# First layer's state products on another engine, and the order of one load and of the K transposes, in an eight-core hybrid network kernel

### Which function is being tuned?

```python
def attn_a(x, Wq, Wk, Wv):                       # first layer; x is layer-normed, (8, 2048, 1024)
    Q, K, V = x @ Wq, x @ Wk, x @ Wv
    m = einsum('btd,bt->td', K, V.sum(-1))
    s = scan(lambda s, mt: 0.96875 * s + mt, m[1:])
    S = concatenate([s[:1], s]).reshape(-1, T).T
    return S * Q
x = x + attn_a(layernorm(x))
x = x + ffn(layernorm(x))        # router dot per token, the better half of the tokens through W1, gelu, W2
x = x + attn_b(layernorm(x))     # ema scan of v, delta-rule scan, then gate/up/down products
x = x + ffn(layernorm(x))
```

### What was edited?

In the first layer, GpSimd instead of DVE multiplies the states of chunks 0 to 5 into `x_tok`; DVE keeps the products of chunks 6 and 7. A product of chunk c starts when the scan of c has ended and, from chunk 2 on, when the dots of chunk c-2 have been taken. The dots are taken two chunks behind the scan instead of one. The statistics of the last tile go from DVE to ACT. In the MLP, the load of the second router row is issued ahead of that of the down weights instead of behind it. In the delta rule, a row's transpose of K comes last among the row's side tiles instead of first.

```diff
+NPOOL = 6
...
-            for i in range(NT - 2):
+            def state_product(c, side):
+                tt = c + side * (NT // 2)
+                sc = s_fm[:, (c % 2) * T:(c % 2 + 1) * T]
+                g.tensor_tensor(out=x_tok[:, tt * D:(tt + 1) * D], in0=x_tok[:, tt * D:(tt + 1) * D],
+                                in1=sc[:, side::2], op=ALU.mult).then_inc(sem('a_prod'), 1)
+
+            def add_x(i):
                 c, side = divmod(i, 2)
                 tt = c + side * (NT // 2)
                 g.wait_ge(sem('a_prod'), at('a_prod', i + 1))
...
+            for c in range(ND - 1):
+                if c < NPOOL:
+                    g.wait_ge(sem('a_s0'), at('a_s0', c + 1))
+                    if c >= 2:
+                        g.wait_ge(sem('a_dots'), at('a_dots', c - 1))
+                    state_product(c, 0)
+                    state_product(c, 1)
+                add_x(2 * c)
+                add_x(2 * c + 1)
...
-            for i in range(NT - 1):
+            for i in range(NT):
...
-                if i == NT - 2:
-                    s.wait_ge(sem('a_xsum'), at('a_xsum', 1))
+                if i >= NT - 2:
+                    s.wait_ge(sem('a_xsum'), at('a_xsum', i - NT + 3))
...
                 v.wait_ge(sem('a_mmm'), at('a_mmm', c + 1))
+                if 2 <= c < NPOOL + 2:
+                    v.wait_ge(sem('a_prod'), at('a_prod', 2 * (c - 1)))
                 v.tensor_tensor_scan(out=sc[:, 1:T], data0=decay[:, 1:T], data1=mps[c % 2][:, 1:T], initial=0.0,
                                      op0=ALU.mult, op1=ALU.add).then_inc(sem('a_scan'), 1)
                 v.drain()
-                v.tensor_copy(sc[:, 0:1], sc[:, 1:2])
-                v.drain()
-                for side in range(2):
-                    tt = c + side * (NT // 2)
-                    v.tensor_tensor(out=x_tok[:, tt * D:(tt + 1) * D], in0=x_tok[:, tt * D:(tt + 1) * D],
-                                    in1=sc[:, side::2], op=ALU.mult).then_inc(sem('a_prod'), 1)
-                if 1 <= c < ND - 1:
-                    router_dot(2 * c - 2)
-                    router_dot(2 * c - 1)
+                ii = v.tensor_copy(sc[:, 0:1], sc[:, 1:2])
+                if c < NPOOL:
+                    ii.then_inc(sem('a_s0'), 1)
+                else:
+                    v.drain()
+                    v.wait_ge(sem('a_prod'), at('a_prod', 2 * c))
+                    for side in range(2):
+                        tt = c + side * (NT // 2)
+                        v.tensor_tensor(out=x_tok[:, tt * D:(tt + 1) * D], in0=x_tok[:, tt * D:(tt + 1) * D],
+                                        in1=sc[:, side::2], op=ALU.mult).then_inc(sem('a_prod'), 1)
+                if 2 <= c < ND - 1:
+                    router_dot(2 * c - 4)
+                    router_dot(2 * c - 3).then_inc(sem('a_dots'), 1)
...
-            router_dot(NT - 4)
-            router_dot(NT - 3)
-            bn_tile_hook(v, NT - 1)
+            for i in range(NT - 6, NT - 2):
+                router_dot(i)
             router_dot_tile(v, 0, ND - 1, NT - 2)
             router_dot_tile(v, 0, NT - 1, NT - 1)
-            v.bn_aggr(ag2[:, 2 * NT - 2:2 * NT], bn12[:, 12 * (NT - 1):12 * NT])
...
             if i < SROWS:
-                lst = [('k', I, i)] + lst
+                lst = lst + [('k', I, i)]
             if i == SROWS - 1:
-                lst = lst + [('s', h, c) for h in range(2) for c in range(ND)]
+                lst = [lst[0], lst[2], lst[1]] + [('s', h, c) for h in range(2) for c in range(ND)]
...
             g.wait_ge(sem(V + 'omm'), at(V + 'omm', NT))
+            g.dma_start(out=r_bcs[1][:, :], in_=wD['f_router'][0, :].partition_broadcast(P)).then_inc(sem('v1_ldr'), 16)
             load_down(0)
...
-            g.dma_start(out=r_bcs[1][:, :], in_=wD['f_router'][0, :].partition_broadcast(P)).then_inc(sem('v1_ldr'), 16)
```

More of the change, by code:

```diff
@@ L100 @@
     [('a_scan', 8), ('ab_MT', 1)],
+    [('a_s0', 6)],
+    [('a_dots', 6)],
     [('a_prod', 16), ('ab_tmm0', 36)],
@@ L107 @@
     [('a_xsum', 2)],
-    [('a_tstat', 15), ('ab_tev0', 36)],
+    [('a_tstat', 16), ('ab_tev0', 36)],
     [('ab_tmm1', 32)],
@@ L326, in router_dot_tile @@
     def router_dot_tile(v, inv, tt, i):
-        v.scalar_tensor_tensor(out=dot_scrs[inv][i % 2], in0=x_tok[:, tt * D:(tt + 1) * D], scalar=1.0, in1=r_bcs[inv][:, :],
-                               op0=ALU.mult, op1=ALU.mult, accum_out=m_dot[:, tt:tt + 1])
+        ii = v.scalar_tensor_tensor(out=dot_scrs[inv][i % 2], in0=x_tok[:, tt * D:(tt + 1) * D], scalar=1.0, in1=r_bcs[inv][:, :],
+                                    op0=ALU.mult, op1=ALU.mult, accum_out=m_dot[:, tt:tt + 1])
         if i % 2 == 1:
             v.drain()
+        return ii
     def emit_attn_a():
@@ L717, in router_dot @@
                 v.wait_ge(sem(f'a_xadd{i % 4}'), at(f'a_xadd{i % 4}', 16 * (i // 4 + 1)))
-                router_dot_tile(v, 0, tt, i)
+                return router_dot_tile(v, 0, tt, i)
             v.wait_ge(sem('v0_ldr'), at('v0_ldr', 16))
@@ L743, in attn_a_vector @@
             v.drain()
-            router_dot(NT - 4)
-            router_dot(NT - 3)
-            bn_tile_hook(v, NT - 1)
+            for i in range(NT - 6, NT - 2):
+                router_dot(i)
             router_dot_tile(v, 0, ND - 1, NT - 2)
             router_dot_tile(v, 0, NT - 1, NT - 1)
-            v.bn_aggr(ag2[:, 2 * NT - 2:2 * NT], bn12[:, 12 * (NT - 1):12 * NT])
-            v.drain()
-            v.tensor_scalar(out=ag2[:, 2 * NT - 2:2 * NT - 1], in0=ag2[:, 2 * NT - 2:2 * NT - 1], scalar1=1.0 / 32.0, scalar2=None, op0=ALU.mult)
     def bn_tile_hook(v, tt):
@@ L917, in mod_vector @@
             if inv == 0:
-                v.wait_ge(sem('a_tstat'), at('a_tstat', NT - 1))
+                v.wait_ge(sem('a_tstat'), at('a_tstat', NT))
             else:
@@ L1549, in attn_b_scalar @@
                 for kind, I, j in lst[2:]:
+                    if kind == 'k':
+                        k_tok_evict(I, j)
                     if kind == 'g':
```

### Where does the old version spend its time?

How to read it: one execution, slowest core, us unless ns; L and a number is a source line. 1 busy time by engine, 2 the same in 40 slices (tenths; PEclk the granted TensorE clock), 3 DMA queues, 4 the chain that set the end, 5 groups by cost and what they waited for, 6 DMA issues and landing times.

```text
span 1826.7 us, 23971 instructions; the slowest of 8 cores (1815.8 to 1826.7 us)
## 1 busy us (share of the span) xinstructions
PE 1635.2 (90%) x8376; PEld 792.1 (43%) x8376; DVE 892.2 (49%) x1663; ACT 713.7 (39%) x1092; POOL 191.1 (10%) x243
## 2 busy tenths in 40 slices
PE   0999999953899996999999999989999998499997
PEld 0444444422544443545554544534444443354443
DVE  3899998798112227256442523532223555621122
ACT  4899999258332123402323412421111114724210
POOL 2222222110200014000000000000010000100002
PEclk9999999985899997999999999999999999599999
DMA  9876776565576659910100015165266000475256
GB/s 275 248 257 229 244 234 178 100 112 142 103 108 105 106 128 200 242 27 1 47 1 27 21 44 95 47 111 86 47 110 121 1 1 32 142 212 91 48 92 92
DMA packets 70643, 205.75 MB, mean 113 GB/s; under 512 B 4288, under 2 KB 4352, under 8 KB 70528
## 3 DMA queue, kind: packets, MB, share of 16 engines
q0 software_dynamic: 39424, 93.86, 30.2%
q1 hardware_dynamic: 31104, 110.38, 18.1%
HBM read 229.12 MB, written 33.82 MB: 144 GB/s over the span
## 4 chain that ended last, share of the span: by engine, by line
PE 69%; ACT 10%; DMA 6%; DVE 6%; issue 3%; ACTq 3%; DVEq 1%; SPq 1%; POOL 0%; POOLq 0%
PE v_h1ps L1108 12%; PE v_h2ps L1122 11%; PE mlp_a L1902 6%; PE mlp_a L1890 5%; ACT scr_s L464 4%; ACT scr_s L459 3%; PE ab_bank L1623 3%; PE ab_bank L1630 3%; PE mlp_a L1917 3%; PE ab_big L1604 3%; PE mlp_r L1917 3%; PE ab_bank L1678 3%; PE ab_bank L1573 3%; DMA ring<-x_all 2%; PE ab_bank L1753 2%
## 5 line engine op out<-in xcount | busy, mean ns | idle before, releaser
L1108 PE MATMUL v_h1ps<-m_sel_fm,m_w 128*128 128x512 bf16 (+1 forms) x1152 | 228.1, 359 | 2.2 <-DVE m_sel_fm L1006 2.2
L548 PE MATMUL yps<-ring,diag 128*128 128x512 f32 x448 | 202.2, 604 | 26.3 <-POOL diag L424 26.3
L1122 PE MATMUL v_h2ps<-m_w,m_h1q 128*128 128x512 bf16 x1024 | 222.3, 379 | 0.0
L1049 ACT ACTIVATE m_h1q<-v_h1ps,fb_s 128x512 bf16<-128x512 f32 (+1 forms) x144 | 92.0, 640 | 283.2 <-PE v_h1ps L1108 283.1
L1024 DVE SCALAR_TENSOR_TENSOR m_acc<-v_h2ps,w_sel,m_acc 128x512 f32<-128x512 f32 x96 | 72.0, 751 | 257.6 <-PE v_h2ps L1122 200.0
L1108 PEld LDWEIGHTS v_h1ps<-m_sel_fm,m_w 128*128 128x128 bf16 x1152 | 113.6, 99 | 112.2 <-issue 2.7
L632 DVE SCALAR_TENSOR_TENSOR scr_v<-ring,wvs_bc 128x1024 bf16<-128x1024 f32 x128 | 153.2, 1216 | 0.5 <-issue 0.5
L1122 PEld LDWEIGHTS v_h2ps<-m_w,m_h1q 128*128 128x128 bf16 x1024 | 100.2, 98 | 120.8
L1863 ACT ACTIVATE gate_prod<-mlp_a 128x512 bf16<-128x512 f32 x64 | 38.2, 597 | 271.1 <-PE mlp_a L1890 270.9
L548 PEld LDWEIGHTS yps<-ring,diag 128*128 128x128 f32 x448 | 83.7, 192 | 122.8 <-issue 122.8
L1902 PE MATMUL mlp_a<-xln_fm,wu_buf 128*128 128x512 bf16 x512 | 114.2, 384 | 5.0 <-DVE gate_prod L1826 5.0
(11 more groups left out here) (294 smaller groups left out, 2227.3 us busy)
## 6 DMA issues: line engine op xcount, KB each, us to landing
ring<-x_all SPq DMA_DIRECT2D x64, 1024.0 KB, 8.5
m_w<-fW POOLq DMA_DIRECT2D x16, 2048.0 KB, 16.2
sel_dram<-m_xn SPq DMA_DIRECT2D x32, 264.0 KB, 3.0
y_dram<-x_tok SPq DMA_DIRECT2D x4, 2048.0 KB, 26.0
x_tok<-y_dram SPq DMA_DIRECT2D x16, 512.0 KB, 5.3
x_tok<-y_dram POOLq DMA_DIRECT2D x16, 512.0 KB, 5.4
out<-x_tok SPq DMA_DIRECT2D x4, 2048.0 KB, 16.5
x_tok<-x_all POOLq DMA_DIRECT2D x14, 512.0 KB, 6.7
```

What stands on the lines that cost most here:

```text
L548: ii = t.matmul(yps[tt % 2][:, h * 512:(h + 1) * 512], lhsT=diag_of(n), rhs=x_tile(n)[:, h * 512:(h + 1) * 512], start=(n % B == 0), stop= ...
L1049: s.activation(out=h1q[:, ft * D + r0:ft * D + r0 + w], in_=h1ps[n % 4][:, 0:w], func=AF.Gelu_apprx_tanh, bias=fb1_s[:, q * 8 + ft:q * 8 + ...
L1108: ii = t.matmul(h1ps[n % 4][:, 0:w], lhsT=w1[:, dt * D + ft * P:dt * D + (ft + 1) * P], rhs=sel_fm[:, dt * D + r0:dt * D + r0 + w], start= ...
L1122: ii = t.matmul(h2ps[m % 4][:, :], lhsT=h1q[:, ff * D + rt * P:ff * D + (rt + 1) * P], rhs=w2[:, ff * D + h * 512:ff * D + (h + 1) * 512], ...
```

### How fast was the old version?

| what | value |
|---|---|
| time, median of 3 runs | 1829.42 us (1826.53 to 1829.64) |
| the profiled execution's own time | 1828.48 us |
| its span, slowest core | 1826.7 us |
| PE busy | 1635.2 us, 90% of the span |
| DVE busy | 892.2 us, 49% |
| ACT busy | 713.7 us, 39% |
| POOL busy | 191.1 us, 10% |
| chain that ended last | PE 69%, ACT 10%, DMA 6%, DVE 6% |

### What did the forecast say?

The prediction took DVE to bound the first layer's scan stage; about 9 us there, about 4 us from the router row and about 1.5 us from K's transposes sum to 14.5 us, so 1815 us, range 1809 to 1823.

### Faster or slower?

Change in run time: -0.97%.

The changed kernel takes 1812.95 us (median) against 1829.64 us: the ratio is 0.9903, 95% interval 0.9889 to 0.9916, which is 17.7 us less (15.4 to 20.3). The ratio is taken over the executions outside a slower state, into which some of either kernel fell, so it is not the quotient of the two medians, which differ by 16.7 us. The profiled execution's slowest core went from a span of 1826.7 us to 1811.2 us.

The account below looks back on a forecast made before the run.

Parts of the forecast that it names:

- DVE bounds the scan stage and keeps about 7.2 us a chunk: First layer's scan stage: DVE needs some 9.5 us a chunk, about 7.2 us once the products are on GpSimd.
- The stage's sum: First layer's scan stage: chunks 1 to 5 save about 1.6 us each, the first 2.4 us; about 9 us.
- The round trip sets the new period, near 7.9 us: Scan stage: two GpSimd products, issue of the adds, their landing after 6.7 us and the dots, spread over two chunks.
- the bounds 1.15 to 5.2: Scan stage, one GpSimd product in us: floor DVE's 1.15, ceiling 5.2 from a 128-element diag scaled by eight.
- the ceiling: Scan stage: a GpSimd product takes at most 5.2 us, the 649 ns of a 128-element diag scaled by eight.
- They run beside one scan: Scan stage: two GpSimd products, estimated at 2.25 us each, would fit beside one scan of 4.42 us.
- its strongest way to a slower kernel: Scan stage: GpSimd products of 5.2 us make two issues a chunk take 12 us; about 1838 us, slower given 0.05.
- The tail is even: End of the scan stage: two more dots replace the last tile's statistics, so no gain or loss there.
- The early router row gives about 4 us: MLP, before the up products: the early row frees most of PE's 5.0 us wait, about 4 us.
- K's transposes give about 1.5 us: Delta rule: K's transposes at a row's end remove most of PE's 2.6 us wait for K's eviction, about 1.5 us.

### Why was the prediction right, and where its sizes were off?

The prediction was 1815 us, within 1809 to 1823; measured were 1812.95, against 1829.64 before. **The main cause is that the products of six chunks left VectorE**: with the products back on VectorE alone, and everything else as changed, the first layer's stretch from the first scan to the ranking went from 70.7 back to 79.9 us, and the kernel from 0.9903 to 0.9961 of the time before (1822.71 us).

- *"DVE bounds the scan stage and keeps about 7.2 us a chunk"*: right. The steady period went from 9.5 to 7.22 us. TensorE, which had waited 7.3 us for scans, is now waited for before the first three scans (4.8 us).
- *The stage's sum, "about 9 us"*: near the 10.2 us measured, but partly by luck. Its terms, 1.6 us for each of chunks 1 to 5, 2.4 us for the first chunk and nothing for the tail, add up to 10.4 and not to 9; with 10.4 the forecast would have been 1813.5 us. And the terms were off in both directions. Chunks 1 to 5 gave 11.3 us instead of 8, of which 2.9 in chunk 1, where VectorE now has the scan alone. The first chunk gave 0.1 us and not 2.4: VectorE was done earlier, and then waited 2.2 us for TensorE. The last two chunks lost 1.1 us.
- *"The round trip sets the new period, near 7.9 us"*: too long. Products took 2.37 us each, in the lower part of the bounds 1.15 to 5.2; the ceiling scaled a 128-element instruction by eight, as though all of its 649 ns grew with the elements. With the dots two chunks behind, VectorE waited for a landing at most once on each core, up to 1.2 us, although the adds landed in 7.8 us rather than 6.7. So the period is the 7.22 us of VectorE's own work, and not the round trip. The Trainium skill's 4497 ns for 2048 elements (GPSIMD Engine Reference, section "Elementwise"), from which 2.25 us was estimated, was near; the trace shows 2.37.
- *"They run beside one scan"*: right, but only because the change makes them. Without the wait of a product for the dots ahead of it, a dot took 3.41 us instead of 1.23 and a pair of products 6.62 instead of 4.75, and 7.8 of the 10 us were lost. The prediction did not name this as a risk; its strongest way to a slower kernel, a product of 5.2 us, was the wrong one.
- *"The tail is even"*: not quite. From the last scan to the ranking it went from 16.4 to 17.3 us, because the two more dots cost more than the last tile's statistics had. Later dots and moved statistics together, with the products on VectorE, still brought 1.0 us, because the later dots freed 2.8 us in chunk 1.
- *"The early router row gives about 4 us"*: right in size, 4.5 us in the median of the cores, but its mechanism was only half told. On the slowest cores the wait fell from 5.0 to 1.9 us; the rest came from the 48 matmuls behind the wait, which took 10.52 us instead of 12.75: before, they began at a mean granted clock of 0.61, after at 1.00. With the load put back alone, this stretch took 344.1 us instead of 338.7, up to 346.2 on the slowest core, and the kernel 1820.52 us, 0.9946 of the time before.
- *"K's transposes give about 1.5 us"*: 0.8 us, and that within the spread of the cores. The 2.6 us wait for K's eviction went, but 1.8 us of it came back before the transposes and 0.4 us before another product: TensorE met the evictions at other places. It is the smallest part, and it wasn't run by itself; the row and the transposes together, with the first layer untouched, gave 4.9 us.

Split by the runs, the 0.97% are 0.27% for the router row and the transposes, about 0.1% for later dots and statistics (within its uncertainty) and 0.58% for the products. These are steps from one kernel to the next, so they add up by construction, and the shares depend on the order: with the load put back alone into the changed kernel, the difference is 0.43%, though its interval still allows for 0.27%. Why the whole is 17.7 us by the ratio (16.7 by the medians) and the sum of the stretches' medians only 14 isn't settled. The time is that of the slowest core, which gains more than the median core (the profiled executions' slowest cores differ by 15.5 us). And one stretch between the two changed parts, on unchanged work, took 502.8 us in the one trace of the kernel before and 504.8 to 506.6 us in the traces of all other kernels, also where the first layer was as before; without its 2.3 us the sum would be 16.7.

### What carries over to other kernels?

When an engine bounds a stage, moving a part of its work to an idle engine pays if the two don't meet at a shared resource: place the moved work beside an instruction that doesn't hurt it, with an explicit wait if need be (here it kept 7.8 of 10 us), and lengthen the lag of what consumes it until the round trip is hidden. Count the gain chunk by chunk up to the next limit: in the first two chunks TensorE was that limit, and the products moved there gave nothing (6.9 and 7.0 us a chunk, against 7.1 with them on VectorE). A small load that something small but early waits for belongs ahead of the big loads of its queue; its price is the wait and the slower TensorE behind the wait. A wait that is taken out between evictions and transposes can come back at the next place, as 2.2 of 2.6 us did here, so count it at less than its size.

### What did the runs show that was not expected?

Where a product didn't wait for the dots ahead of it, GpSimd's product and VectorE's dot, each with two operands in SBUF, didn't share but took turns: 1.23 us for the first dot, 3.41 for the second, 6.62 for the two products that beside a scan take 4.75. The scan beside the same products stayed at 4.42 us. And with the router row late, the cores of one execution differed by 7 us (339.0 to 346.2) in the stretch from the first gate product to the second ranking, which takes 338.7 to 338.8 us on all of them when the row is early: part of what looks like a difference of cores was one late load.
